# Cross-attention with a two-step gated recurrence: the keys centred by a mean, W loaded ahead of slab 1

**Profile.** One profiled execution on the slowest core, in us unless ns is written; L12 is line 12 of the kernel. 1 busy time (PEld: TensorE's weight loads), 2 busy tenths in 40 slices (PEclk: granted clock), 3 DMA queues, 4 the chain that ended last, 5 costly groups with the idle time before them and its releaser, 6 DMA issues.

```text
span 103.6 us, 1890 instructions
## 1 busy us (share of the span) xinstructions
PE 97.7 (94%) x620; PEld 86.4 (83%) x620; DVE 74.6 (72%) x194; ACT 49.8 (48%) x107; POOL 33.6 (32%) x60
## 2 busy tenths in 40 slices
PE   6999999989999999999999999999999999999930
PEld 6999896979997789887888888999988888899920
DVE  0455598999999989996841899999923014798980
ACT  0516997336288970177316932643204163721630
POOL 5005329539881069670600007005000040000540
PEclk9999999999999999999999999999999999999997
DMA  2999999900000000000000000000200002400066
GB/s 33 276 366 427 403 399 387 331 32 0 9 0 3 0 0 0 0 0 6 0 0 0 0 0 0 3 0 6 101 0 0 0 0 82 171 6 28 23 206 199
DMA packets 5465, 9.06 MB, mean 87 GB/s; under 512 B 464, under 2 KB 3408, under 8 KB 5456
## 3 DMA queue, kind: packets, MB, share of 16 engines
q1 hardware_dynamic: 4448, 6.77, 18.3%
q10 hardware_dynamic: 1008, 2.18, 5.9%
HBM read 6.85 MB, written 2.10 MB: 86 GB/s over the span
## 4 chain that ended last, share of the span: by engine, by line
PE 71%; DMA 10%; DVE 9%; SPq 2%; POOL 2%; issue 1%; ACT 1%; DVEq 0%; POOLq 0%; ACTq 0%
PE p_ring L1068 33%; PE p_ring L1120 11%; DMA XX<-xx 10%; PE p_ring L1147 9%; PE p_ring L1129 5%; PE p_slab L1046 4%; PE p_scores L993 2%; PE p_slab L1035 1%; PE p_slab L1036 1%; DVE X L782 1%; DVE st L679 1%; PE p_slab L1171 1%; PE p_scores L1171 1%; DVE st L617 1%; PE p_probsT L1011 1%
## 5 line engine op out<-in xcount | busy, mean ns | idle before, releaser
L457 ACT ACTIVATE gate<-p_ring,bias 128x512 f32<-128x512 f32 x24 | 16.4, 691 | 27.7 <-PE p_ring L1129 21.0
L1068 PE MATMUL p_ring<-HT_hi,W_lo 128*128 128x512 f32 (+1 forms) x56 | 15.7, 364 | 0.0
L1068 PE MATMUL p_ring<-HT_hi,W_hi 128*128 128x512 f32 (+1 forms) x56 | 15.7, 369 | 0.0
L1068 PE MATMUL p_ring<-HT_lo,W_hi 128*128 128x512 f32 (+1 forms) x56 | 14.8, 363 | 0.0
L1068 PEld LDWEIGHTS p_ring<-HT_hi,W_lo 128*128 128x128 f32 x56 | 9.8, 188 | 1.7
L1068 PEld LDWEIGHTS p_ring<-HT_lo,W_hi 128*128 128x128 f32 x56 | 9.6, 188 | 1.4
L1068 PEld LDWEIGHTS p_ring<-HT_hi,W_hi 128*128 128x128 f32 x56 | 9.1, 189 | 1.3 <-issue 0.2
L717 DVE SCALAR_TENSOR_TENSOR add<-gate 128x512 f32<-128x512 f32 x8 | 5.5, 687 | 5.4 <-ACT gate L457 5.4
L340 POOL TENSOR_TENSOR U_lo<-U,U_hi 128x256 fp32r<-128x256 f32 x8 | 6.2, 803 | 9.4 <-ACT U_hi L487 6.2
L737 DVE SCALAR_TENSOR_TENSOR C_lo<-C,C_hi 128x512 fp32r<-128x512 f32 x8 | 5.4, 683 | 4.2 <-ACT C_hi L466 4.2
L360 POOL TENSOR_TENSOR XX<-head,XX 128x512 f32<-128x512 f32 x2 | 2.6, 1296 | 17.8 <-ACT head L472 17.8
(11 more groups left out here) (146 smaller groups left out, 228.1 us busy)
## 6 DMA issues: line engine op xcount, KB each, us to landing
X<-x SPq DMA_DIRECT2D x2, 512.0 KB, 10.2
XX<-xT SPq DMA_DIRECT2D x2, 512.0 KB, 6.9
out<-XX SPq DMA_DIRECT2D x3, 256.0 KB, 2.2
out<-X SPq DMA_DIRECT2D x3, 256.0 KB, 2.2
XX<-xx ACTq DMA_DIRECT2D x2, 256.0 KB, 6.4
XX<-xx SPq DMA_DIRECT2D x2, 256.0 KB, 6.1
XX<-xx SPq DMA_DIRECT2D x1, 512.0 KB, 10.3
XX<-xx ACTq DMA_DIRECT2D x1, 512.0 KB, 10.4
```

What stands on the lines that cost most here:

```text
L457: nc.scalar.activation(gate[:, q, oc], p_ring[n % RING][:], ACT.Tanh, bias=bias[:, c:c + 1], scale=1.0 if q == 2 else 0.5).then_inc(s_act, 1)
L1068: last = mm(bank[:, half(h)], w[:, k, q, oc * P:(oc + 1) * P], ht[:, STEPS * g + t, k, half(h)], start=(start and k == 0), stop=(stop and ...
```

**Old kernel.**

| | before |
|---|---|
| median of 3 runs | 104.78 us |
| profiled execution | 105.29 us, span 103.6 us, mean granted TensorE clock 0.994 |
| busy: PE, PEld, DVE | 97.7, 86.4, 74.6 us |
| busy: ACT, POOL | 49.8, 33.6 us |
| chain that ended last | PE 71%, DMA 10%, DVE 9%, POOL 2% |
| gates with HT (L1068) in that chain | 33% |
| input transfers | 276 to 427 GB/s in slices 2 to 8 (2.6 to 20.7 us) |

**Reference program.**

```python
def _L0_xattn_ref(proj_p, proj_q, W, b):
    trans_q = jnp.einsum('bqh,oh->bqo', proj_q, W) + b
    att_weights = jnp.einsum('bph,bqh->bpq', proj_p, trans_q)
    att_norm = jax.nn.softmax(att_weights, axis=-1)
    att_vec = jnp.einsum('bpq,bqh->bph', att_norm, proj_q)
    return jax.nn.relu(jnp.einsum('bph,oh->bpo', att_vec, W) + b)

def _L0_ffn_ref(x, wf, uf, bf, wi, ui, bi, wc, uc, bc, wo, uo, bo, in_c):
    def step(c, xt):
        ft = jax.nn.sigmoid(xt @ wf.T + c @ uf.T + bf)
        it = jax.nn.sigmoid(xt @ wi.T + c @ ui.T + bi)
        gt = jnp.tanh(xt @ wc.T + c @ uc.T + bc)
        return (ft * c + it * gt, None)
    c_final, _ = lax.scan(step, c0, x)
    return jnp.tanh(jnp.einsum('tbi,oi->tbo', x, wo) + c_final @ uo.T + bo)

x = x + _L0_xattn_ref(_layernorm(x, axis=-1), ctx_1024, L0_xattn_W, L0_xattn_b)
x = x + _L0_ffn_ref(_layernorm(x, axis=-1), ...)
```

**Change tried.** Before, `W_c` (the weights less their row means) was multiplied by the context in eight matmuls, and `b_c` (the bias less its mean) added. Now the mean of T over features is formed by itself, by matmuls with the broadcast row means (`keys_mean`) on top of the mean of the bias; ScalarE copies it to `T_mean`, and VectorE writes Tc_T = T + b - T_mean straight from the banks of T. The copies of T itself wait for that. Slab 0 comes in two transfers of 512 KB, one half of the slab on each queue, where four transfers of 256 KB brought rows on one queue and transposes on the other. W of the gates is issued ahead of x of slab 1. The lists of all engines are reordered; the diff has their heads, up to the first gates.

```diff
-        W_c = sb("W_c", [P, KC, D])
-        b_c = sb("b_c", [P, KC])
+        T_mean = sb("T_mean", [P, STEPS * KEYS])
...
-        p_tc = (p_slab[0], p_slab[1])
+        p_tmean = p_slab[0]
         p_rows = p_ring[2]
-        p_bmean = p_ring[1]
         p_uc0 = p_ring[1]
...
             n = V_COUNT + CW_COLS
             sp.dma_start(vec_CW[:, 0:n], vec_cw[:, 0:n]).then_inc(l_cw[0], 16)
-            for h in range(2):
-                sp.dma_start(XX[:, 0, h, 0], xx[:, 0, h, 0]).then_inc(l_x[0, h], 16)
+            sp.dma_start(XX[:, 0, 0], xx[:, 0, 0]).then_inc(l_x[0, 0], 16)
             sp.dma_start(U[:, 0, 0:GATES], uT[:, 0, 0:GATES]).then_inc(l_u[0], 16)
+            sp.dma_start(W[:, 0, 0:GATES], wT[:, 0, 0:GATES]).then_inc(l_w[0], 16)
             sp.dma_start(XX[:, 1, 0], xx[:, 1, 0]).then_inc(l_x[1, 0], 16)
-            sp.dma_start(W[:, 0, 0:GATES], wT[:, 0, 0:GATES]).then_inc(l_w[0], 16)
             sp.dma_start(X2[:, 0], x2[:, 0]).then_inc(l_x[2, 0], 16)
             sp.wait_ge(s_scores, TILES)
...
             deviation1(0, 0, 2)
             deviation1(0, 2, TILES)
-            u_lo(0, 0)
+            w_lo(0, 0)
+            w_lo(0, 1)
             deviation1(1)
-            w_lo(0, 0)
-            t_mixed()
             deviation2(0, 0)
-            deviation2(0, 1)
-            w_head_lo(0)
-            w_lo(0, 1)
             w_lo(0, 2)
             w_lo(1, 0)
+            deviation2(0, 1)
+            u_lo(0, 0)
...
             n = V_COUNT + CW_COLS
             act.dma_start(vec_CW[:, n:], vec_cw[:, n:]).then_inc(l_cw[1], 16)
-            for h in range(2):
-                act.dma_start(XX[:, 0, h, 1], xx[:, 0, h, 1]).then_inc(l_xT[f"0_{h}"], 16)
+            act.dma_start(XX[:, 0, 1], xx[:, 0, 1]).then_inc(l_x[0, 1], 16)
             act.dma_start(U[:, 1, 0:GATES], uT[:, 1, 0:GATES]).then_inc(l_u[1], 16)
+            act.dma_start(W[:, 1, 0:GATES], wT[:, 1, 0:GATES]).then_inc(l_w[1], 16)
             act.dma_start(XX[:, 1, 1], xx[:, 1, 1]).then_inc(l_x[1, 1], 16)
-            act.dma_start(W[:, 1, 0:GATES], wT[:, 1, 0:GATES]).then_inc(l_w[1], 16)
             act.wait_ge(s_warm, 1)
             nc.scalar.activation(warm[:], warm[:], ACT.Exp).then_inc(s_warm, 1)
...
-            def tc_copy(oc):
-
-                act.wait_ge(s_tcps, oc + 1)
-                act.wait_ge(s_bc, 1)
-                nc.scalar.add(Tc_T[:, oc], p_tc[oc][:, 0:STEPS * KEYS], b_c[:, oc:oc + 1]).then_inc(s_tc, 1)
+            def t_mean():
+
+                act.wait_ge(s_tmps, 1)
+                nc.scalar.copy(T_mean[:], p_tmean[:, 0:STEPS * KEYS]).then_inc(s_tmean, 1)
 
             def t_copy(oc):
 
-                act.wait_ge(s_tps, KC)
+                act.wait_ge(s_tc, oc + 1)
                 keys = p_t[oc][:, 0:STEPS * KEYS].rearrange("p (t k) -> p t k", t=STEPS)
...
+            t_mean()
+            t_copy(0)
             t_copy(1)
-            t_copy(0)
-            tc_copy(1)
+            exponentials(0, 0)
             t_rows_copy()
-            u_hi(0)
-            exponentials(0, 0)
-            t_hi()
+            exponentials(0, 1)
             probs_T_copy(0, 0, 2)
-            exponentials(0, 1)
             w_hi(0)
             w_hi(1)
             probs_T_copy(0, 2, TILES)
             exponentials(1, 0)
             exponentials(1, 1)
+            t_hi()
+            u_hi(0)
             h_hi(0, 0)
-            w_head_hi()
...
-            def w_centered(k):
-
-                dve.wait_ge(s_wmean, k + 1)
-                nc.vector.tensor_scalar(W_c[:, k], CW[:, k, 0:D], w_mean[:, k, 0:1], None,
-                                        ALU.subtract).then_inc(s_wc, 1)
-
-            def bias_centered():
-
-                dve.wait_ge(s_bmean, 1)
-                nc.vector.tensor_tensor(b_c[:], vec[:, V_ATTN:V_ATTN + KC], p_bmean[:, 0:1].to_broadcast([P, KC]),
-                                        ALU.subtract).then_inc(s_bc, 1)
-
             def tc_copy(oc):
 
-                dve.wait_ge(s_tcps, oc + 1)
-                dve.wait_ge(s_bc, 1)
-                nc.vector.tensor_scalar(Tc_T[:, oc], p_tc[oc][:, 0:STEPS * KEYS], b_c[:, oc:oc + 1], None,
-                                        ALU.add).then_inc(s_tc, 1)
+                dve.wait_ge(s_tps, oc + 1)
+                dve.wait_ge(s_tmean, 1)
+                nc.vector.scalar_tensor_tensor(Tc_T[:, oc], p_t[oc][:, 0:STEPS * KEYS], vec[:, V_ATTN + oc:V_ATTN + oc + 1],
+                                               T_mean[:], ALU.add, ALU.subtract).then_inc(s_tc, 1)
...
             w_means()
-            w_centered(0)
-            w_centered(1)
-            bias_centered()
+            tc_copy(0)
+            tc_copy(1)
             stats1(0, 0)
-            tc_copy(0)
             stats1(0, 1)
             score_max(0, 0, 2)
             max_scaled(0, 0, 2)
             score_max(0, 2, TILES)
+            max_scaled(0, 2, TILES)
             reciprocal(0, 0, 2)
-            max_scaled(0, 2, TILES)
             normalise(0, 0, 2)
+            reciprocal(0, 2, TILES)
+            normalise(0, 2, TILES)
             stats1(1, 0)
             stats1(1, 1)
-            t_lo()
-            reciprocal(0, 2, TILES)
-            normalise(0, 2, TILES)
+            residual(0, 0)
             score_max(1)
+            stats2(0, 0)
             max_scaled(1)
-            residual(0, 0)
-            stats2(0, 0)
+            stats1(2, 0)
             residual(0, 1)
+            stats2(0, 1)
             reciprocal(1)
-            stats2(0, 1)
+            layernorm(0, 0)
             normalise_again(1)
-            layernorm(0, 0)
             layernorm(0, 1)
             normalise(1)
             layernorm(0, 2)
             layernorm(0, 3)
+            score_max(2)
             bias_first()
             h_lo(0, 0)
...
-                    pe.wait_ge(l_xT[f"0_{a // 2}"], 16)
+                    pe.wait_ge(l_x[0, a // 2], 16)
...
-            def fill(n, bank, free, count):
-
-                pe.wait_ge(free, count)
+            def fill(n, bank, free=None):
+
+                if free is not None:
...
-                pe.wait_ge(s_bc, 1)
...
                 for oc in range(KC):
-                    last = mm(p_bmean[:, 0:WIDE], mean_w[:], vec[:, V_ATTN + oc:V_ATTN + oc + 1].to_broadcast([P, WIDE]),
-                              start=(oc == 0), stop=(oc == KC - 1))
-                last.then_inc(s_bmean, 1)
-
-            def tc_transposed(k):
-
-                pe.wait_ge(s_wc, k + 1)
-                t_transposed(W_c, k, p_tc, s_tcps)
+                    mm(p_tmean[:, 0:n], mean_w[:], vec[:, V_ATTN + oc:V_ATTN + oc + 1].to_broadcast([P, n]),
+                       start=(oc == 0), stop=False)
+
+            def keys_mean(k):
+
+                pe.wait_ge(l_cw[k], 16)
+                pe.wait_ge(s_wmean, k + 1)
+                last = mm(p_tmean[:, 0:STEPS * KEYS], w_mean[:, k, 0:1].to_broadcast([P, P]), CW[:, k, D:],
+                          start=False, stop=(k == KC - 1))
+                if k == KC - 1:
+                    last.then_inc(s_tmps, 1)
...
-            keep_warm(35, p_ring[0])
+            keep_warm(29, p_ring[0])
             t_transposed(CW, 0, p_t, s_tps)
-            keep_warm(1, p_ring[0])
             bias_mean()
+            keys_mean(0)
+            keys_mean(1)
             t_transposed(CW, 1, p_t, s_tps)
-            tc_transposed(0)
-            tc_transposed(1)
-            fill(3, p_rows, s_bc, 1)
+            keep_warm(5, p_slab[1])
+            scores(0, 0, 2)
+            scores(0, 2, TILES)
+            keep_warm(2, p_slab[1])
             t_rows()
-            scores(0, 0, 2)
-            fill(2, p_uc0, s_bc, 1)
-            scores(0, 2, TILES)
+            fill(5, p_uc0)
+            probs_turn(0, 0, 2)
             u_c0(0, 0)
-            fill(1, p_rows, s_trc, 1)
+            fill(2, p_rows, s_trc)
+            attend(0, 0)
+            probs_turn(0, 2, TILES)
+            scores(1)
             u_c0(0, 1)
             u_c0(0, 2)
-            probs_turn(0, 0, 2)
-            scores(1)
-            attend(0, 0)
-            probs_turn(0, 2, TILES)
             u_c0(1, 0)
             attend(0, 1)
             u_c0(1, 1)
-            fill(1, p_rows, s_trc, 1)
             u_c0(1, 2)
+            fill(1, p_rows, s_trc)
             scores(2)
-            fill(1, p_rows, s_trc, 1)
             h_turn(0, 0)
             probs_turn(1)
             h_turn(0, 1)
             gate_h(0, 0, 0, 0)
             gate_h(0, 0, 2, 0)
             gate_h(0, 0, 1, 0)
+            gate_h(0, 0, 3, 0)
             gate_l(0, 0, 0, 0)
...
```

More of the change, by code:

```diff
@@ L168, in build @@
         l_x = {(s, h): sem(f"l_x{s}_{h}") for s, h in ((0, 0), (0, 1), (1, 0), (1, 1), (2, 0), (3, 0))}
-        l_xT = {n: sem(f"l_xT{n}") for n in ("0_0", "0_1", 2, 3)}
+        l_xT = {n: sem(f"l_xT{n}") for n in (2, 3)}
         stored = [sem(f"stored{j}") for j in range(TILES)]
@@ L386, in _ @@
             u_lo(0, 1)
+            w_head_lo(0)
             u_lo(1, 1)
```

(184 more changed lines are left out.)

64 lines of the change are left out of this document (25 added, 39 removed).

**Effect.** Change in run time: +2.6%.

| | before | after |
|---|---|---|
| median | 104.70 us (104.33 to 105.25, 4 runs) | 107.50 us (107.24 to 107.85, 4 runs) |
| ratio | | 1.0265 (95% interval 1.021 to 1.0319) |
| profiled execution | 105.29 us, span 103.6 us | 107.50 us, span 105.8 us |
| first turn of H of slab 0, first gate matmul | 21.65, 23.10 us | 21.70, 23.54 us |
| busy TensorE between 23 and 60 us | 37.00 of 37 us | 35.72 of 37 us |

The change costs 2.8 us. The two traces hold 2.2 us of that, since the profiled execution of the kernel before was itself 0.6 us slower than its median.

What follows compares the result with a forecast made beforehand. TensorE, without gaps from its first gate matmuls to about 95 us, was taken as the bound, its start set by slab 0's first turn through slab 1. 104.8 + 1.4 = 106.2 us; predicted 106.1 us, range 104.2 to 107.2 us.

Steps and rivals of the forecast that it cites:

- The first turn moves from 21.65 to 23.1 us.: First turn of H of slab 0 on TensorE, set by slab 1's chain of waits: +1.4 us.
- slab 1's scaled maximum comes 2.0 us later (18.8 us): Ahead of the first turn: maximum from 16.8 to about 18.8 us; scores(2) end near 23.1 instead of 21.3 us.
- Slab 1 was to land near 14.8 us: Input transfers: W's two parts (0.77 MB) pass ahead of slab 1, which lands near 14.8 instead of 12.94 us.
- one rate of 400 GB/s throughout: Input transfers: they run back to back at about 400 GB/s up to 15 us.
- other way to the turn, through the first residual: VectorE: residual about 0.5 us sooner, then a maximum (0.47) and half slab 2's statistics (about 1.0); turn 1.1 us later.
- strongest way to the other side: Slab 1 lands earlier, the residual starts 2 us sooner: 103.3 us; faster by over 1% got 0.17.
- W ahead of slab 1 costs 1.9 us of landing.: Input transfers: W's two parts (0.77 MB) issued ahead delay slab 1's landing by 1.9 us.
- TensorE's work after that is the same in another order, and it had no waits there that could be saved: TensorE after the first turn: no waits to save; the orders at the end worth 0.2 us at most.

**Why the prediction had the direction right, and the size and the place wrong.**

**The main cause.** The change made the kernel 2.8 us slower because its new lists put waits into the stretch in which TensorE had none, and made VectorE's last pieces ahead of it longer. About 1.2 us is one line of VectorE's list: the statistics of the second half of slab 2 stand behind the first H of that slab, which waits for GpSimd. Each half's layernorm makes a round from VectorE to GpSimd and back, and the second round begins only when the first is over. With that line put back alone the kernel took 106.15 us against 107.50, and both stalls ahead of slab 2's turns, 0.74 and 0.43 us, were gone. Another 0.84 us is contention at the start of the gates, where GpSimd and VectorE hold each other up: with VectorE's line put back and the head's remainders late on GpSimd the kernel took 106.25 us, and with GpSimd's sum T_one and the remainder of U moved away from VectorE's short pieces as well it took 105.41. The last 0.7 us over the kernel before is not settled by a run. The trace of that last kernel takes 0.31 us longer from the first gate to the end (80.77 us against 80.46), with a stall of 0.52 us ahead of slab 1's second turn. The other 0.4 us would then lie ahead of the first gate, as an estimate, since the traced execution of the kernel before was 0.6 us slower than its median.

**"The first turn moves from 21.65 to 23.1 us."** This was the term that was to carry the whole sum, 1.4 us, and it was mis-sized: in the traces the first turn came at 21.70 us. Taken against an execution of the kernel before at its median it moved by some 0.6 us, an estimate that no trace shows. The prediction gave two ways to the turn. One was that slab 1's scaled maximum comes 2.0 us later (18.8 us) and the scores of slab 2, which stand ahead of the turn on TensorE, with it. This was the way that set the turn, but the maximum came at 17.55 us, 0.7 us later, and these scores began at 19.59 us, 0.3 us later. Behind that lies the landing. Slab 1 was to land near 14.8 us and landed at 13.63. With the same number of bytes ahead of it, slab 1 landed on SyncE's queue at 11.43 us where slab 0 came in two transfers of 512 KB, and at 12.94 us where it came in four of 256 KB. So the larger transfers paid 1.5 of the 2.2 us that W's place cost. The prediction reckoned with one rate of 400 GB/s throughout, while the page shows 276 GB/s in the second slice before and 362 after. The prediction's other way to the turn, through the first residual, was mis-sized too. The residual started at 15.39 us, 2.0 us earlier than before, not 0.5: the statistics ended at 15.4 us, not 16.8, and it no longer stood behind the scaled maximum that waits for GpSimd. That paid for the maximum and the statistics of slab 2 put between. (The prediction's own terms for this way, 0.5 us gained, 0.47 and 1.0 us lost, make 1.0 us and not the 1.1 us it states.) The prediction told this early residual as the strongest way to the other side, with 103.3 us. The residual came as described, the gain did not, for by then the turn no longer hung on it but on the scores of slab 2.

**"W ahead of slab 1 costs 1.9 us of landing."** Right for the landing: it moved 2.2 us in the new lists (13.63 against 11.43) and 1.8 us on SyncE's queue in the old ones. Wrong as a price. In the new lists VectorE waited 0.37 us for slab 1, and with slab 1 ahead of W again the kernel was slower, 108.16 us: W's casts on ScalarE and its remainders on GpSimd came 0.6 us later, the remainders stand ahead of slab 1's deviation, and the first turn came at 22.26 us. In the old lists the same swap cost 9.3 us (113.97 against 104.66): TensorE was busy 0.21 of 3.00 us from 13 to 16 us, and its granted clock was 0.50, the level of 1.2 GHz, from 16 to 32 us. The mean of 0.87 between 13 and 16 us puts the fall near 15.2 us, inside the 2.8 us for which TensorE stood idle behind scores that waited for slab 1. The Trainium skill, on the page "TensorE: Matmul & The Clock Gate", section "HAM oscillation — how this bites in real kernels", describes such falls of the clock in a kernel whose TensorE waits for transfers between groups of matmuls. This trace agrees in that the clock fell during such a wait. Whether the reordered head or the earlier landing lets W go first in the kernel after was not tried apart.

**"TensorE's work after that is the same in another order, and it had no waits there that could be saved."** Both halves are true, and the conclusion was wrong: this is the step that put the rest of the loss at nothing. An order that has no waits cannot gain, but it can lose. The prediction read the new lists up to the first gates only and took the rest as neutral, within 0.2 us. TensorE lost 1.28 of 37 us between 23 and 60 us (35.72 busy against 37.00). Put into stalls, that is 0.44 us at the first lo pass, 0.27 us ahead of slab 1's second turn and 1.17 us ahead of slab 2's turns. Whoever had followed slab 2 through the new VectorE list would have seen the second statistics behind an H that needs GpSimd, whose own list had about 4 us of new work ahead of it (0.79 and 1.19 us of the head's remainders, 0.53 and 1.46 us of slab 3's deviation).

**What the prediction did not have: GpSimd beside VectorE.** In the kernel after, GpSimd makes U_lo and T_one from 22.1 to 24.1 us; before, it was idle from 21.8 to 23.5. The last pair of H took 1.14 us there, 0.73 us with GpSimd quiet. The bias of 4 columns took 0.67 us against 0.17, and it ended with T_one. In a run where it started earlier against T_one it took 1.06 us and again ended with it. Two starts and the same end, without data between the two, speak for an instruction that is held until the other is over and not slowed. The Trainium skill says that of the pair of ports that the two engines share, on the page "SBUF — State Buffer", section "Who interferes with whom": whoever comes first has it for the whole instruction, and a `tensor_scalar` can be among those that are held. These traces agree, by the two ends within 0.03 us of each other. The same section has a `tensor_tensor` with both inputs in SBUF contend with a GpSimd instruction that reads SBUF. T_two, which is of that kind, took 1.30 us where it began beside T_one, ending 0.54 us after it, and 0.69 us with GpSimd idle. HT_lo, one input of which is in PSUM, took 0.68 us beside T_one (23.18 and 23.35 us in the fastest of the repaired kernels) and 0.68 us without it.

**The explanation tried first** also failed in part. The late deviation of slab 2 on GpSimd (45.26 us, with the statistics ready at 43.4) looked like the cause of both stalls, since the chain runs through it. With the head's remainders moved away the deviation came at 43.85 us and the kernel took 107.54 us, no less than 107.50: the stall moved from the first turn to the second. With VectorE's line alone, and GpSimd as late as ever (45.01 us), both stalls went. The chain named a link that was late, not the one that had to move.

**What to carry to other kernels.**

Where every engine has a fixed list and the busiest one has no gap, a new order is to be read as a risk everywhere, not only where the change was meant to act. Follow each slab's round trips: the producer of a second half must not stand behind a consumer of the first half that waits for another engine. And a small instruction on VectorE can last as long as the GpSimd instruction beside it, so the short critical pieces (a bias, the last H) want GpSimd quiet.

**What was not expected of the hardware.**

- Four transfers of 256 KB on two queues brought slab 0 by 8.58 us, two of 512 KB by 7.27 us. The next slab behind the same bytes landed 1.5 us earlier on SyncE's queue (11.43 against 12.94 us) and 1.1 us earlier on ScalarE's (11.99 against 13.11). What makes the difference, fewer issues, fewer packets or longer runs, was not tried apart.
- A `tensor_scalar` of 128x4 took 0.17, 0.67 and 1.06 us, by what GpSimd did beside it.
- Within 2.8 us without work on TensorE, from 13.1 to 15.8 us, its granted clock fell to 0.50 and stayed there until 32 us, although TensorE was busy for all of 16 to 32 us. Sixteen score matmuls took 3.67 us there and 1.98 us at a clock of 1.00, and a landing 1.8 us later cost 9.3 us in all.
